# Column halves for some TensorE products of a layer pipeline

**Profiler page.** How to read it: one execution, slowest core, us unless ns; L and a number is a source line. 1 busy time by engine, 2 the same in 40 slices (tenths; PEclk the granted TensorE clock), 3 DMA queues, 4 the chain that set the end, 5 groups by cost and what they waited for, 6 DMA issues and landing times.

```text
span 1714.0 us, 66992 instructions
## 1 busy us (share of the span) xinstructions
PE 1628.3 (95%) x27395; PEld 1336.7 (78%) x27395; DVE 1480.7 (86%) x2314; ACT 1326.8 (77%) x2789; POOL 1331.4 (78%) x1798
## 2 busy tenths in 40 slices
PE   7999959999899999999999999998999999999997
PEld 5777647888788788788878878886888887888776
DVE  6887758999799899899989989997998998999884
ACT  6888746878688788788878778886887877788774
POOL 7777567888688788878878878887887888888770
PEclk9999979999999999999999999999999999999998
DMA  3588416565765656766567656657565566656554
GB/s 123 192 289 318 177 40 147 122 157 123 210 150 131 151 121 151 212 142 144 136 148 195 162 127 137 152 134 204 135 154 132 136 161 197 148 124 151 130 128 109
DMA packets 101393, 265.55 MB, mean 155 GB/s; under 512 B 26720, under 2 KB 34912, under 8 KB 101088
## 3 DMA queue, kind: packets, MB, share of 16 engines
q1 hardware_dynamic: 101088, 261.26, 60.5%
HBM read 45.15 MB, written 27.26 MB: 42 GB/s over the span
## 4 chain that ended last, share of the span: by engine, by line
PE 74%; POOL 5%; issue 4%; ACT 2%; DVE 1%; POOLq 0%; ACTq 0%; DVEq 0%
PE ps L1876 11%; PE ps L1878 9%; PE ps L1877 9%; PE ps L1936 9%; PE ps L1893 9%; PE ps L1915 7%; PE ps L1925 4%; PE ps L2005 3%; PE ps L1993 2%; POOL rot L1331 2%; PE ps L1995 2%; PE ps L1994 2%; PE ps L1907 2%; POOL rot L1389 1%; PE ps L1967 1%
## 5 line engine op out<-in xcount | busy, mean ns | idle before, releaser
L1331 POOL TENSOR_TENSOR rot<-rot 128x512 f32<-128x512 f32 x380 | 491.0, 1308 | 70.0 <-DVE rot L1466 70.0
L1466 DVE TENSOR_TENSOR rot<-ps,rope_l 128x1024 f32<-128x1024 f32 x380 | 463.0, 1219 | 28.9 <-ACT sq L1630 17.4
L1389 POOL TENSOR_TENSOR rot<-rot,rnorm 128x1024 f32<-128x1024 f32 x190 | 361.7, 1904 | 17.7 <-POOL rnorm L1359 0.4
L1876 PE MATMUL ps<-w_t,xs_hi 128*128 128x512 f32 x764 | 346.6, 454 | 18.8 <-PEq L369 11.1
L1640 ACT ACTIVATE un<-ps 128x512 f32<-128x512 f32 x384 | 229.4, 597 | 138.0 <-PE ps L1878 129.1
L1878 PE MATMUL ps<-w_t,xs_lo 128*128 128x512 f32 x764 | 305.8, 400 | 1.2 <-issue 1.2
L1877 PE MATMUL ps<-w_t,xs_hi 128*128 128x512 f32 x764 | 303.9, 398 | 0.0
L1630 ACT ACTIVATE sq<-ps 128x512 f32<-128x512 f32 x380 | 227.8, 600 | 46.8 <-PE ps L1878 38.1
L1452 DVE TENSOR_REDUCE ssum<-sq 128x16 f32<-128x1024 f32 x190 | 230.0, 1211 | 12.6 <-ACT sq L1630 12.6
L1893 PE MATMUL ps<-ident_s,rot 128*128 128x128 f32 x1536 | 234.0, 275 | 5.6 <-ACT kT L1656 4.1
L1893 PEld LDWEIGHTS ps<-ident_s,rot 128*128 128x128 f32 x1536 | 187.6, 141 | 62.6 <-issue 16.6
(11 more groups left out here) (152 smaller groups left out, 3323.5 us busy)
## 6 DMA issues: line engine op xcount, KB each, us to landing
vk<-un SPq DMA_DIRECT2D x1440, 128.0 KB
w_t<-weights_dram SPq DMA_DIRECT2D x48, 512.0 KB, 6.3
weights_dram<-rot SPq DMA_DIRECT2D x12, 1024.0 KB, 5.1
weights_dram<-sq SPq DMA_DIRECT2D x24, 512.0 KB, 3.8
raw<-wqk_dram SPq DMA_DIRECT2D x24, 256.0 KB, 4.4
wvt_s<-wvt_dram SPq DMA_DIRECT2D x12, 256.0 KB, 5.3
wo_s<-wo_dram SPq DMA_DIRECT2D x12, 256.0 KB, 5.5
w_s<-w_dram SPq DMA_DIRECT2D x6, 341.0 KB, 4.2
```

Source lines behind the costliest of these rows:

```text
L1331: last = G.tensor_tensor(cos[:, :, s, :], cos[:, :, s, :], sin[:, :, 1 - s, :], ALU.add)
L1389: G.tensor_tensor(v, v, rnorm[:, t, kind * H:(kind + 1) * H, None].broadcast_to([P, H, D]), ALU.mult).then_inc(nrm_g.sem, 1)
L1466: V.tensor_tensor(dst, src[:, None, :, :].broadcast_to([P, 2, H // 2, D]), tab[:, :, None, :].broadcast_to([P, 2, H // 2, D]), ALU.mult).t ...
L1876: M.matmul(bank, x_hi, w_t[:, j, 0, :], start=True, stop=False)
```

**Timings so far.**

- median of 3 runs: 1715.33 us (1711.8 to 1715.91)
- the profiled execution: 1715.85 us, span 1714.0 us
- TensorE matmul (PE): 1628.3 us busy, 95%, 27,395 instructions
- TensorE weight load (PEld): 1336.7 us, 78%, 27,395 instructions
- VectorE / ScalarE / GpSimd busy: 1480.7 / 1326.8 / 1331.4 us
- instructions of all engines: 66,992
- instruction queues q8 and q14: 218 packets, 3.57 MB; 87 packets, 0.71 MB
- chain of waits: PE 74%, POOL 5%, issue 4%
- mean granted TensorE clock: 0.984

**Reference program.**

```python
for i in range(DEPTH):          # 6; 16 heads of 64 channels, windows of 32 tokens
    x = attn_layer(shift_tokens(x), Wqkv[i], q_scale[i], k_scale[i], Wo[i]) + x
    x = ffn_layer(shift_tokens(x), ln_g[i], ln_b[i], W1[i], b1[i], W2[i], b2[i]) + x
# attn_layer: l2norm of q and k, rotary tables, softmax over this window and the one before, @ Wo
# ffn_layer: layernorm, a * gelu(gate) of 2*341 channels, @ W2
```

**Patch.** Eight of the 16 projections of a unit (`IN_HALVES`) are computed for columns 0 to 255 and 256 to 511 of the bank one after the other. In the first and third unit of each layer one of them, (0, 0), is kept whole or has only its last two products halved. The last feed-forward product (`feed_w2`) runs as two halves of 128 columns, and the four value products of the head pair (1, 1) as two halves of 64 columns. In the first layer five pairs of head projections are halved. A unit then has 1152 TensorE instructions, weight loads and waits counted.

```diff
+HALVES = (slice(0, 256), slice(256, 512))
+IN_HALVES = ((1, 7), (0, 7), (0, 0), (0, 1), (0, 2), (0, 3), (0, 4), (0, 5))
+VALUES_IN_HALVES = ((1, 1),)
+HEADS_IN_HALVES = ((1, 0), (1, 1), (2, 0), (2, 1), (3, 1))
...
+                        step = P if (b, k) in HEADS_IN_HALVES else T
                         for i in range(2):
-                            last = M.matmul(ps[:, bank, i * T:(i + 1) * T], wh[:, k, 2 * pair + i, :], xnT[:, :], start=True, stop=True)
+                            for at in range(0, T, step):
+                                last = M.matmul(ps[:, bank, i * T + at:i * T + at + step], wh[:, k, 2 * pair + i, :], xnT[:, at:at + step],
+                                                start=True, stop=True)
...
+                def whole_products(n, t, j):
+
+                    if (t, j) not in IN_HALVES or (t, j) == (0, 0) and n % B == 0:
+                        return 3
+                    return 1 if (t, j) == (0, 0) and n % B == 2 else 0
...
-                    M.matmul(bank, x_hi, w_t[:, j, 0, :], start=True, stop=False)
-                    M.matmul(bank, x_hi, w_t[:, j, 1, :], start=False, stop=False)
-                    last = M.matmul(bank, x_lo, w_t[:, j, 0, :], start=False, stop=True)
+                    products = ((x_hi, 0), (x_hi, 1), (x_lo, 0))
+                    whole = whole_products(n, t, j)
+                    for i, (v, w) in enumerate(products[:whole]):
+                        last = M.matmul(bank, v, w_t[:, j, w, :], start=i == 0, stop=i == 2)
+                    if whole == 1:
+                        for i in (1, 2):
+                            v, w = products[i]
+                            for cols in HALVES:
+                                last = M.matmul(bank[:, cols], v, w_t[:, j, w, cols], start=False, stop=i == 2 and cols is HALVES[1])
+                    elif whole == 0:
+                        for cols in HALVES:
+                            for i, (v, w) in enumerate(products):
+                                last = M.matmul(bank[:, cols], v, w_t[:, j, w, cols], start=i == 0, stop=i == 2)
...
-                        for k in range(4):
-                            last = M.matmul(ps[32 * k:32 * k + 32, SO[t], 0:C], pT[:, a, 32 * k:32 * k + 32], vk[:, 4 * t + k, a, :],
-                                            start=a == 0, stop=a == PAIRS - 1)
+                        for cols in (slice(0, C // 2), slice(C // 2, C)) if (t, a) in VALUES_IN_HALVES else (slice(0, C),):
+                            for k in range(4):
+                                last = M.matmul(ps[32 * k:32 * k + 32, SO[t], cols], pT[:, a, 32 * k:32 * k + 32], vk[:, 4 * t + k, a, cols],
+                                                start=a == 0, stop=a == PAIRS - 1)
...
-                    for i, (_, rows) in enumerate(PIECES):
-                        last = M.matmul(ps[:, FB, 0:T], w2_s[0:rows, i, :], hid[0:rows, i, :], start=i == 0, stop=i == 2)
+                    for cols in (slice(0, P), slice(P, T)):
+                        for i, (_, rows) in enumerate(PIECES):
+                            last = M.matmul(ps[:, FB, cols], w2_s[0:rows, i, :], hid[0:rows, i, cols], start=i == 0, stop=i == 2)
```

**Forecast.** TensorE, busy 1628 of 1714 us, was taken to set the pace. 1715 less 30 us of stops plus 10 us for halves gives 1695 us; shorter issue gaps bring it to 1693 us, range 1678 to 1738 us.

**After the run.** The kernel now needs 1.6% less time.

| | before | after |
|---|---|---|
| median | 1715.62 us (1711.8 to 1720.93, 4 runs) | 1688.24 us (1687.07 to 1693.85, 4 runs) |
| span of the profiled execution | 1714.0 us | 1685.0 us |

The ratio is 0.9843, 95% interval 0.9819 to 0.9868: 27 us less.

A forecast was written before the change was run, and what follows sets the result against it.

The forecast's parts named there:

- TensorE sets the pace and nothing else gives way: Whole kernel: TensorE, busy 1628 of 1714 us, pays added time and gains removed stops in full; no wait, buffer or transfer changes.
- The stops before the score products: TensorE stops 16 times before a score product, 29.7 us in all, where a 256-instruction block boundary falls badly.
- The halves bring the count to 1152, four and a half blocks: Per unit: 76 added instructions turn 1076 into 1152, so the block boundary has only two places in the unit.
- Never, or in every second unit: With two boundary places per unit, stops come never, for 1693 us, or in every second unit, for 1743 us.
- the likeliest case: Stops at the scores never come: 30 us saved, 1693 us forecast; faster had chance 0.66.
- two cases, none or 2 us: Block boundaries in the units: either no stops, or one bad place with 24 stops of 2 us, 48 us.
- The halves cost 10 us: Split products: eight projections a unit cost about 8 us over 48 units, feed-forward and value pieces 0 to 4 us.
- 32 us of stops: Stops removed: 30 us before the score products, plus shorter issue gaps that take 1695 us to 1693 us.
- The other side: Slower kernel: one of two boundary places is bad, 48 us of stops against 30, 1743 us; slower had chance 0.22.

**Why the prediction was right.**

The kernel went from 1715.62 to 1688.24 us (ratio 0.9843, 0.9819 to 0.9868). The main cause is the place of the 256-instruction blocks in which TensorE's program is fetched: the stops at block boundaries within the units fell from 40.6 to 16.4 us. 1693 us was forecast.

**TensorE sets the pace and nothing else gives way.** Right. Every kernel measured moved with TensorE's stops or with the time of its unit.

**The stops before the score products are TensorE running out of fetched instructions.** The prediction inferred it from a period of 147.6 us, 5.07 units, against a boundary that drifts round in 4.9 units. Shown: every long gap within the units lies at one and the same position of 256 in the instruction stream, and the packet for the next block lands 1.2 to 1.6 us before the gap ends. No block of any kernel here, with or without a stop, was entered sooner than 1.2 us after its packet. With the halves of all units kept, and only 80 instructions of the first layer taken out, the kernel took 1744.27 us; with 32 taken out 1672.48 us.

The Trainium skill, "Runtime: NRT & Kernel Launch", "Instruction fetch mechanics", says that the instruction memory is refilled in 16 KiB blocks of 256 instructions, the next while the present one runs. The trace agrees: 232 packets of 16,384 bytes, one for each 256 instructions. The same section calls the cost of a block crossing "mostly hidden"; in this case that does not hold for blocks that TensorE runs through in less than 3.4 us, and the measurement decides.

**The halves bring the count to 1152, four and a half blocks; they have no gain of their own.** Right. Without any halved product, with 76 waits a unit in their place, put between projection products, the kernel took 1681.68 us. With the halved projections alone, 1124 instructions to the unit, it took 1718.22 us, no faster than before.

**Never, or in every second unit.** Right in form, wrong in size, for the likeliest case. The forecast was no stop at all. There is one in every second unit, a gap of 0.4 to 1.1 us between two starts, at a feed-forward product behind the scores, 16.4 us in sum. The prediction knew two cases, none or 2 us, and missed that a stop has a graded length, the 3.4 us that a block must last less what it does last. With 16 instructions fewer ahead of the units these stops go, and the kernel takes 1674.27 us.

**The halves cost 10 us.** This term was over-sized. Summed from start to start, the 16 projections of a unit take 12.30 us before and after, the value products 3.79 us, and only the last feed-forward product goes from 1.30 to 1.34 us: 2 us over 48 units. The 0.01 us for each split was a difference of two distances read to 0.01 us. It was not added up right either: eight projections of three products at 0.01 us give 11.5 us over 48 units, where the forecast had 8 us. The forecast took away 32 us of stops and put 10 us of halves on top, 22 us less in all. The runs show 24 us of stops gone and 2 us for the halves. Two errors, both of 8 us, cancel, and that is luck. The 5 us by which the kernel came out faster still are in neither term and were not taken apart.

**The other side.** With one bad place the forecast was 1743 us. With the boundaries 80 instructions off, the kernel took 1744.27 us. The number agrees by chance: the forecast had 24 stops of 2 us, 48 us, and 10 us for the halves, while the trace shows 63 us of stops. It was no remote danger: of six places tried with the same units, three gave 1672 to 1674 us, the change 1688 us, one the time of before and one 28 us more than before.

What stays open: why a stop ends 1.2 to 1.6 us after its packet has landed. No run here changes that time. Also open is why a unit takes 0.7 us longer when three projections stand between its scores, and what makes some packets start 3 us late while hardly any data moves.

**What to carry to other kernels.**

When an engine stops for "issue" in front of dense small instructions, count its instructions to the stops: if they lie at one position of 256, suspect the fetch; if the instruction packet lands just ahead of each restart, it is the cause, and the useful questions are how fast the engine runs through the block ahead of the stop and whether a large transfer runs beside it. In an unrolled pipeline, a unit of whole or half blocks fixes the boundaries in few places; then move the whole stream by some instructions ahead of it and measure several places, since the same units gave anything from 1672 to 1744 us. Added instructions are free only where the engine has long work to cover them: two waits before the last 512-column product of a projection cost nothing, and one among 32-column value products cost 46 ns.

**What the runs showed of the hardware.**

- The packet with the next 256 TensorE instructions started about when the present 256 were entered, one block ahead: in the kernel before, 1.0 us after the entry in the median. It took 0.9 to 1.8 us. The next block was never entered sooner than 1.2 us after it had landed, in over 2600 blocks of 13 kernels.
- An instruction packet was held up beside data. At a new layer's reload, with 3.6 MB moved in 10 us, it started 5.4 to 5.7 us after the block was entered where the median is 1.0 us, and the gap between matmul starts was 4.7 us long. With the reload cut from 512 to 32 KB a transfer the same two packets started after 3.0 and 2.8 us, and the gaps were 2.0 and 2.2 us.
- 80 instructions in the first layer alone, which has no part in the later ones, moved the time by 56 us (1688.24 to 1744.27 us), with 63.0 us of stops in place of 16.4 us. A small edit anywhere ahead in such a kernel can change its time by more than the whole change gained, through the place of the blocks only.
